# A graph-attention layer on 8 cores: ScalarE takes the negative parts out of PSUM, the lone rows' products stand together, the aggregate is copied by tile, and the mean's column is reduced inside the guard

## The chip, the cores and the metric

The kernel runs on all 8 cores of one Trainium2 chip, four on each of two dies, every core on its own 512 of the 4096 rows and without any exchange between them. The metric is the device time of the slowest core in microseconds, as the median of several executions. A profile shows one execution, core by core.

## The reference

Each of 4096 rows of 128 features is normalised and passed through a ReLU, then through one hyperbolic attention layer whose result is added to the input. Cut to what matters:

```python
h = maximum(layernorm(x), 0)
logx = arccosh(max(h[:, :1], 1 + EPS)) * h[:, 1:] / norm(h[:, 1:])      # logmap0
h_in = concat([0, logx @ W_gcn])                                         # exp and log maps in between cancel
hh = h_in @ W_att
e = hh @ a_att[:F] + (hh @ a_att[F:]).T
att = softmax(where(adj > 0, e, MASK_FILL), axis=1)                      # 4096 x 4096
emb = proj(elu(att @ hh))                                                # elu(v) = v if v > 0 else exp(v) - 1
out = x + expmap0(sigmoid(logmap0(emb)))
```

The score splits into a part of the row and a part of the neighbour, and a softmax over a row doesn't see the former. So a neighbour's weight is one number, and a row's result is a sum over its neighbours, divided by the sum of their weights. A row without any neighbour (a lone row) takes the mean over all rows.

## The kernel before

Every core works on all 4096 rows as 32 tiles of 128, with its own 512 rows first (4 tiles, OWN, in two halves of HALF = 2). The instructions of each engine stand in an order written out by hand, and semaphores tie the engines together; a `Chain` (`step`) makes VectorE wait for its own last instruction. While tiles come in, VectorE centres them, TensorE transposes and probes them, and ScalarE squares, scales and rounds them. For the sum over neighbours (L928), TensorE multiplies each tile's features, split into a high and a low half, by a mask of the edges, into `pAgg` (bank 0). The sum over all rows goes into two columns, `pMean` (L934, semaphore mean_made).

The change lies behind that, where nothing is left to stream:

- `guard` (L622 to L628) reduces the squares of some probes and sets `any_bad`, from which a flag is made that would start a second, general computation (turn 1). With these inputs that one isn't run.
- `finish` on ScalarE (L373) copies the aggregate from `pAgg` to `aggS` in two halves (L376, agg_ready), takes exponentials of the negative parts `m` (L381, ex_ready), one square (L384), then logarithms, a table load and the tanh of every tile into `sg` (L395).
- `outputs` on TensorE (L964): the mean's column times W2 (L966, mW_made); then, for each half, the products of two tiles of `aggS` with W2 (L972) and those of the lone rows, a single row `nrow` against a single row `mW` (L977), into one bank per half, `pOut[0]` and `pOut[1]` (banks 6 and 7); out_made follows each half.
- `epilogue` on VectorE (L758): the mean's column (L761, mcol_ready), the copy of its product (L763, mW_ready), `nrow` of both halves (L768), then for each half the reciprocal of the weights' sum (L774), `h` = product times reciprocal (L775) and its negative part `m` (L777, m_ready); for each half `e` = max(m - 1, h) with m the exponential (L782) and the squares of e (L754). A chain of small instructions gives each row's scale; the sums over (sg + 2) sg (L805) get a constant added (L808, s2_ready), GpSimd takes the power -1/2 of it (L263), and VectorE adds 1 to sg in the meantime (L809). The last steps are ech and esh from two exponentials (L818, L819), esh's scaling (L822), the result's first column (L825) and its rows (L827), stored in two DMAs.

Of the kernel before, what the change touches and what calls it, by code (L numbers as in the profile page):

```python
# [20 lines left out]
P = 128  # L21
N = 4096
F = 128
TILES = N // P
ROWS = N // CORES
OWN = ROWS // P
# [32 lines left out]
LEAST_SQUARE = 1e-30  # L59

# [21 lines left out]
def layer(nc, x, adj, weights, out):  # L82
# [3 lines left out]
    with ctx:  # L86
# [52 lines left out]
        rden, s1, s2 = (col(n, OWN) for n in ("rden", "s1", "s2"))  # L139
# [37 lines left out]
        summed, agg_ready, nrow_ready, out_made = sem("summed"), sem("agg_ready"), sem("nrow_ready"), sem("out_made")  # L177
        m_ready, ex_ready, e_ready, act_s1_ready = sem("m_ready"), sem("ex_ready"), sem("e_ready"), sem("act_s1_ready")
        length_ready, eroot_ready = sem("length_ready"), sem("eroot_ready")
        ez_ready, elw_ready, ef_ready, sg_ready = sem("ez_ready"), sem("elw_ready"), sem("ef_ready"), sem("sg_ready")  # L180
        s2_ready, einv_ready, n_ready, exp_ready = sem("s2_ready"), sem("einv_ready"), sem("n_ready"), sem("exp_ready")
        esh_ready = sem("esh_ready")
# [89 lines left out]
        def _(act):  # L272
# [139 lines left out]
        def _(dve):  # L412
# [200 lines left out]

            def bounds():
# [55 lines left out]

            run(statistics_of(0))
# [86 lines left out]
            def epilogue(turn):  # L758

                dve.wait_ge(mean_made, turn + 1)  # L760
                dve.tensor_reduce(mcol[:, :], pMean, AX.X, ALU.add).then_inc(mcol_ready, 1)  # L761
# [3 lines left out]
                for half in range(2):  # L765
                    own = slice(half * HALF * P, (half + 1) * HALF * P)
                    dve.wait_ge(agg_ready, 2 * turn + half + 1)
                    dve.tensor_scalar(nrow[:, own], aggS[0:1, own], 0.0, 1.0 / N, ALU.is_equal,  # L768
                                      ALU.mult).then_inc(nrow_ready, 1)
                for half in range(2):  # L770
# [4 lines left out]
                    step(dve.tensor_tensor(h[:, tiles, :], pOut[half],  # L775
# [265 lines left out]
```

## Time and profile before

| | us |
|---|---|
| median of 3 runs | 63.69 (63.63 to 64.26) |
| the profiled execution | 63.81 |
| its span, first to last instruction, slowest core | 61.9 |
| spans of the 8 cores | 61.2 to 61.9 |

The profiled execution took 1.9 us more than its span: what lies before the first and behind the last instruction. Every time in the rows counts from the start of the span of its core. Rows of the timeline name start and length, so that the length of an instruction (from its start to its end) and the distance to the next one are two different numbers: instructions on one engine overlap.

### The profile page before, as it was taken

Reading aid. Unit: us, or ns where it says so; the run is one execution under the profiler, and the core shown is the slowest. Engines: PE = TensorE matmul, PEld = TensorE weight load, DVE = VectorE, ACT = ScalarE, POOL = GpSimd, SP = SyncE. Lnnn points to the kernel's source line nnn. Section 1 sums busy time; section 2 is a strip of 40 time slices with the busy share of each in tenths; the row PEclk is TensorE's granted clock in tenths of the full one; section 3 lists DMA queues with packets and bytes.
Section 4 is the critical chain, followed back from the end, with each engine's and each line's share of the span. In section 5 each row is a group of like instructions: output and inputs, shape, how many; then the busy total and the mean of one; then the engine's idle time right before and its main releaser. Section 6 shows DMA issues by size and latency. Waiting matters only on the chain.

```text
span 61.9 us, 1034 instructions; the slowest of 8 cores (61.2 to 61.9 us)
## 1 busy us (share of the span) xinstructions
PE 41.2 (66%) x248; PEld 29.9 (48%) x248; DVE 48.2 (78%) x262; ACT 37.9 (61%) x143; POOL 7.6 (12%) x21
## 2 busy tenths in 40 slices
PE   0003949799999959999999999999999400000000
PEld 0003939699999959962344555444738300000000
DVE  0067399999989999999989999999965788492900
ACT  2506509398199986998959999997040345941000
POOL 5000099900000000300000300000000000016000
PEclk9999999999999999999999999999999855555555
DMA  0799999999999999999999940000000000000050
GB/s 0 185 143 282 267 344 262 208 161 159 156 180 164 161 159 169 164 164 180 172 175 161 167 77 0 0 0 0 11 0 0 0 0 0 0 0 0 11 167 19
DMA packets 2888, 6.92 MB, mean 112 GB/s; under 512 B 320, under 2 KB 832, under 8 KB 2880
## 3 DMA queue, kind: packets, MB, share of 16 engines
q0 software_dynamic: 1152, 4.19, 42.4%
q1 hardware_dynamic: 1584, 2.49, 15.1%
q10 hardware_dynamic: 144, 0.13, 0.6%
q8 instruction: 4, 0.07, 0.5%
q14 instruction: 4, 0.03, 0.3%
HBM read 10.75 MB, written 0.26 MB: 178 GB/s over the span
## 4 chain that ended last, share of the span: by engine, by line
DVE 45%; ACT 25%; PE 9%; DMA 7%; issue 4%; POOL 2%; SPq 1%; DVEq 0%; ACTq 0%
ACT sb_full L323 11%; DVE sb_stats L421 8%; DVE sb_z L425 7%; DMA sb_w_all<-weights 7%; ACT sb_arena L329 5%; PE bank L972 2%; PE bank L977 2%; ACT L392 2%; DVE sb_junk L805 2%; DVE sb_arena L611 2%; POOL sb_einv L263 2%; ACT sb_zT L292 2%; PE bank L885 2%; DVE sb_n L625 2%; PE bank L890 1%
## 5 line engine op out<-in xcount | busy, mean ns | idle before, releaser
L928 PE MATMUL bank<-sb_arena 128*128 128x512 bf16 x64 | 17.4, 424 | 0.0
L282 ACT ACTIVATE sb_arena<-sb_z 128x127 f32<-128x127 f32 x30 | 8.9, 298 | 5.2 <-DVE sb_z L425 5.2
L900 PEld LDWEIGHTS bank<-sb_probe,sb_zT 128*128 128x128 f32 x48 | 11.1, 333 | 0.0
L900 PE MATMUL bank<-sb_probe,sb_zT 128*128 128x24 f32 x48 | 10.5, 367 | 0.0
L421 DVE BATCH_NORM_STATS2 sb_stats<-sb_xs 128x6 f32<-128x128 f32 x32 | 7.6, 284 | 3.6 <-DMA sb_xs<-x 3.6
L323 ACT ACTIVATE sb_full<-sb_z,sb_gs 128x127 f32<-128x127 f32 x32 | 10.2, 389 | 0.2 <-DVE sb_gs L586 0.2
L928 PEld LDWEIGHTS bank<-sb_arena 128*128 128x128 f16 x64 | 6.2, 105 | 7.7 <-issue 1.9
L611 DVE TENSOR_SCALAR sb_arena<-sb_raw,sb_pw 128x512 bf16<-128x512 bf16 x32 | 9.6, 348 | 0.0
L885 PE MATMUL bank<-sb_idf,sb_z 128*128 128x128 f32 x32 | 8.8, 429 | 1.2 <-DVE sb_z L425 1.2
L425 DVE TENSOR_SCALAR sb_z<-sb_xs,sb_nmean 128x128 f32<-128x128 f32 x32 | 7.7, 286 | 0.1
L885 PEld LDWEIGHTS bank<-sb_idf,sb_z 128*128 128x128 f32 x32 | 6.8, 244 | 1.6 <-DVE sb_z L425 1.1
L602 DVE TENSOR_TENSOR sb_arena<-sb_full,sb_arena 128x508 f16<-128x508 f32 x8 | 5.5, 685 | 0.4
L282 ACT ACTIVATION_READ_ACCUMULATOR sb_arena<-sb_z 128x1 f32 x30 | 5.7, 190 | 0.0
L247 POOL DMA_DIRECT2D sb_raw<-adj x8 | 4.5, 597 | 6.3 <-DMA sb_xs<-x 6.3
L329 ACT ACTIVATE sb_arena<-sb_full 128x508 f16<-128x508 f32 x8 | 5.0, 622 | 0.2
L292 ACT ACTIVATE sb_zT<-bank 128x512 f32<-128x512 f32 (+1 forms) x8 | 4.6, 590 | 0.7 <-PE bank L885 0.7
L909 PE MATMUL bank<-sb_w_all 128*128 128x1 f32 x2 | 0.6, 349 | 5.6 <-DMA sb_w_all<-weights 5.6
L263 POOL TENSOR_TENSOR sb_einv<-sb_s,sb_minus_half 128x4 f32<-128x4 f32 x1 | 1.1, 1144 | 20.9 <-DVE sb_s L808 20.9
L909 PEld LDWEIGHTS bank<-sb_w_all 128*128 128x128 f32 x2 | 0.5, 314 | 5.6 <-issue 5.6
L257 POOL CAST sb_iqp<-sb_iq 128x16 f16<-128x16 f32 x2 | 0.6, 282 | 21.1 <-DVE sb_iq L594 21.1
L934 PEld LDWEIGHTS bank<-sb_iqp,sb_arena 128*128 128x128 f16 x64 | 2.4, 97 | 1.4 <-issue 0.5
L381 ACT ACTIVATE sb_m<-sb_m 128x256 f32<-128x256 f32 x2 | 0.8, 418 | 3.0 <-DVE sb_m L777 3.0
(133 smaller groups left out, 57.9 us busy)
## 6 DMA issues: line engine op xcount, KB each, us to landing
sb_raw<-adj POOLq DMA_DIRECT2D x8, 512.0 KB, 16.9
sb_xs<-x SPq DMA_DIRECT2D x7, 256.0 KB, 6.4
sb_w_all<-weights SPq DMA_DIRECT2D x1, 257.0 KB, 4.3
out<-sb_res SPq DMA_DIRECT2D x2, 128.0 KB, 2.3
sb_xs<-x ACTq DMA_DIRECT2D x1, 128.0 KB, 3.0
sb_xs<-x SPq DMA_DIRECT2D x1, 128.0 KB, 2.8
```

What stands on the lines that cost most here:

```text
L247: pool.dma_start(raw[:, n * AT:(n + 1) * AT, :].rearrange("p t i -> p (t i)"), adj[n]).then_inc(adj_in[n], 16)
L282: last = act.activation(zsq[:, t, 1:F], z[:, t, 1:F], ACT.Square, accum_out=s[:, t:t + 1])
L292: act.activation(kept[:, g % 2, :], pZT[g % 2][:, :], ACT.Copy).then_inc(zT_ready, 1)
L323: last = act.activation(full[:, n % BUFFERS, k, 1:F], z[:, t, 1:F], ACT.Copy, scale=gs[:, t:t + 1])
L329: act.activation(ghi[:, n * CT:(n + 1) * CT, 1:F], full[:, n % BUFFERS, :, 1:F], ACT.Copy).then_inc(hi_ready, 1)
L421: return dve.bn_stats(stats[:, t, :], xs[:, t, :])
L425: dve.tensor_scalar(z[:, t, :], xs[:, t, :], nmean[:, t:t + 1], 0.0, ALU.add, ALU.max).then_inc(z_ready, 1)
L602: dve.tensor_tensor(glo[:, tiles, 1:F], full[:, n % BUFFERS, :, 1:F], ghi[:, tiles, 1:F], ALU.subtract).then_inc(lo_ready, 1)
L611: dve.tensor_scalar(mask[:, t, :], raw[:, t, :], 0.0, pw2[:, t:t + 1], ALU.is_gt, ALU.mult).then_inc(masks_ready, 1)
L885: last = pe.transpose(pZT[g % 2][:, t * P:(t + 1) * P], z[:, g * GT + t, :], idf[:, :])
L900: last = pe.matmul(pProbe[t // (TILES // 2)][:, t % (TILES // 2), :], zT[:, g % 2, k * P:(k + 1) * P], probe[:, :], start=True, stop=True)
L928: return pe.matmul(pAgg[:, :], features, edges, start=start and t == 0, stop=stop and t == TILES - 1)
```

## The change

The mean's column is reduced in `guard`, behind its first reduction, and no longer at the head of `epilogue`. ScalarE copies the aggregate in four instructions, a tile each, and TensorE waits for each tile. TensorE takes the lone rows of both halves between the products of the first half and those of the second. VectorE makes the reciprocal and its negation, `nrden`, for both halves first. ScalarE reads the products in PSUM and writes Relu of the product times `nrden`, which is the negative part with its sign turned, two instructions a half, and takes exp of minus that. VectorE makes `h` only then: it waits for m_ready, so that the two engines don't read a bank together. Column 0 of `sg` is set once at the start to sqrt(F) - 1, so that (sg + 2) sg gives F - 1 there, and the sums run over all 128 columns without L808. At the end esh is made ahead of ech.

```diff
             def finish(turn):
                 act.wait_ge(summed, turn + 1)
-                for half in range(2):
-                    act.activation(aggS[:, half * HALF * P:(half + 1) * HALF * P],
-                                   pAgg[:, half * HALF * P:(half + 1) * HALF * P], ACT.Copy).then_inc(agg_ready, 1)
+                for t in range(OWN):
+                    act.activation(aggS[:, t * P:(t + 1) * P], pAgg[:, t * P:(t + 1) * P], ACT.Copy).then_inc(agg_ready, 1)
                 for half in range(2):
                     tiles = slice(half * HALF, (half + 1) * HALF)
+                    act.wait_ge(nrden_ready, 2 * turn + half + 1)
+                    for t in range(half * HALF, (half + 1) * HALF):
+                        last = act.activation(m[:, t, :], pOut[half][:, t - half * HALF, :], ACT.Relu,
+                                              scale=nrden[:, t:t + 1])
+                    last.then_inc(m_ready, 1)
                     act.wait_ge(m_ready, 2 * turn + half + 1)
-                    act.activation(m[:, tiles, :], m[:, tiles, :], ACT.Exp).then_inc(ex_ready, 1)
+                    act.activation(m[:, tiles, :], m[:, tiles, :], ACT.Exp, scale=-1.0).then_inc(ex_ready, 1)
...
             def guard():
...
                 step(dve.tensor_reduce(n2[:, :], probe_sq[:, :, :], AX.X, ALU.add))
+                mean_column(0)
                 step(dve.tensor_tensor(bad[:, :], pb[:, :], n2[:, :], ALU.is_gt))
...
             def epilogue(turn):
-                dve.wait_ge(mean_made, turn + 1)
-                dve.tensor_reduce(mcol[:, :], pMean, AX.X, ALU.add).then_inc(mcol_ready, 1)
                 dve.wait_ge(mW_made, turn + 1)
...
                     step(dve.reciprocal(rden[:, tiles], pOut[half][:, :, 0]))
+                    dve.tensor_scalar(nrden[:, tiles], rden[:, tiles], -1.0, None, ALU.mult).then_inc(nrden_ready, 1)
+                for half in range(2):
+                    tiles = slice(half * HALF, (half + 1) * HALF)
+
+                    dve.wait_ge(m_ready, 2 * turn + half + 1)
                     step(dve.tensor_tensor(h[:, tiles, :], pOut[half],
                                            rden[:, tiles].unsqueeze(2).to_broadcast([P, HALF, F]), ALU.mult))
-                    dve.tensor_scalar(m[:, tiles, :], h[:, tiles, :], 0.0, None, ALU.min).then_inc(m_ready, 1)
-                for half in range(2):
-                    tiles = slice(half * HALF, (half + 1) * HALF)
-
                     dve.wait_ge(ex_ready, 2 * turn + half + 1)
...
+                dve.wait_ge(counted, 1)
                 for t in range(OWN):
 
                     dve.wait_ge(sg_ready, OWN * turn + t + 1)
-                    last = dve.scalar_tensor_tensor(junk[:, t, 1:F], sg[:, t, 1:F], 2.0, sg[:, t, 1:F], ALU.add,
+                    last = dve.scalar_tensor_tensor(junk[:, t, :], sg[:, t, :], 2.0, sg[:, t, :], ALU.add,
                                                     ALU.mult, accum_out=s2[:, t:t + 1])
-                step(last)
-                dve.tensor_scalar(s2[:, :], s2[:, :], F - 1.0, None, ALU.add).then_inc(s2_ready, 1)
+                last.then_inc(s2_ready, 1)
+                dve.wait_ge(s2_ready, turn + 1)
                 dve.tensor_scalar(sg[:, :, 1:F], sg[:, :, 1:F], 1.0, None, ALU.add)
...
                 dve.wait_ge(exp_ready, turn + 1)
-                dve.tensor_tensor(ech[:, :], eep[:, :], een[:, :], ALU.add)
-                step(dve.tensor_tensor(esh[:, :], eep[:, :], een[:, :], ALU.subtract))
+                step.start(dve.tensor_tensor(esh[:, :], eep[:, :], een[:, :], ALU.subtract))
+                dve.tensor_tensor(ech[:, :], eep[:, :], een[:, :], ALU.add).then_inc(ech_ready, 1)
+                step.end()
...
-                dve.wait_ge(esh_ready, turn + 1)
+                dve.wait_ge(ech_ready, turn + 1)
                 dve.scalar_tensor_tensor(res[:, :, 0], ech[:, :], 0.5, xs[:, 0:OWN, 0], ALU.mult, ALU.add)
+                dve.wait_ge(esh_ready, turn + 1)
...
             def outputs(turn):
...
+                of_neighbours(0)
+                pe.wait_ge(mW_ready, turn + 1)
+                of_lone_rows(0).then_inc(out_made, 1)
+                of_lone_rows(1)
+                of_neighbours(1).then_inc(out_made, 1)
```

`of_neighbours(half)` holds the two products of `aggS` with W2 as before, with a wait for agg_ready ahead of each; `of_lone_rows(half)` holds the two of `nrow` with `mW`, behind a wait for nrow_ready. Ahead of everything VectorE runs `dve.memset(sg[:, :, 0], COUNTED).then_inc(counted, 1)`.

On TensorE the rows from the mean's product to the second out_made, before (bank6 and bank7 hold the products of the two halves):

```order
L966 MATMUL bank2<-sb_W2,sb_mcol 1x128 [waits mcol_ready]
L972 MATMUL bank6<-sb_W2,sb_aggS 128x128 [waits agg_ready]
L972 MATMUL bank6<-sb_W2,sb_aggS 128x128
L977 MATMUL bank6<-sb_mW,sb_nrow 128x128 [waits mW_ready,nrow_ready]
L977 MATMUL bank6<-sb_mW,sb_nrow 128x128
L972 MATMUL bank7<-sb_W2,sb_aggS 128x128 [waits agg_ready]
L972 MATMUL bank7<-sb_W2,sb_aggS 128x128
L977 MATMUL bank7<-sb_mW,sb_nrow 128x128 [waits mW_ready,nrow_ready]
L977 MATMUL bank7<-sb_mW,sb_nrow 128x128
```

and in the changed kernel, whose line numbers differ (L984, L989 and L997 stand for L966, L972 and L977):

```order
L984 MATMUL bank2<-sb_W2,sb_mcol 1x128 [waits mcol_ready]
L989 MATMUL bank6<-sb_W2,sb_aggS 128x128 [waits agg_ready] x2
L997 MATMUL bank6<-sb_mW,sb_nrow 128x128 [waits nrow_ready,mW_ready]
L997 MATMUL bank6<-sb_mW,sb_nrow 128x128
L997 MATMUL bank7<-sb_mW,sb_nrow 128x128 [waits nrow_ready]
L997 MATMUL bank7<-sb_mW,sb_nrow 128x128
L989 MATMUL bank7<-sb_W2,sb_aggS 128x128 [waits agg_ready] x2
```

The lone rows of bank7 moved ahead of its neighbours, and every product of neighbours has a wait of its own.

On VectorE the rows from the first out_made to the second half's e, before (L754 is a row's sum of squares and its read-out):

```order
L774 RECIPROCAL sb_rden<-bank6 128x2 [waits out_made]
L775 TENSOR_TENSOR sb_h<-bank6,sb_rden 128x256 [waits dve_step]
L777 TENSOR_SCALAR sb_m<-sb_h 128x256 [waits dve_step]
L774 RECIPROCAL sb_rden<-bank7 128x2 [waits out_made]
L775 TENSOR_TENSOR sb_h<-bank7,sb_rden 128x256 [waits dve_step]
L777 TENSOR_SCALAR sb_m<-sb_h 128x256 [waits dve_step]
L782 SCALAR_TENSOR_TENSOR sb_e<-sb_m,sb_h 128x256 [waits ex_ready]
L754 ISA sb_junk,sb_s1<-sb_e 128x127 [waits e_ready]
L754 ISA sb_s1 128x1
L754 ISA sb_junk,sb_s1<-sb_e 128x127
L754 ISA sb_s1 128x1
L782 SCALAR_TENSOR_TENSOR sb_e<-sb_m,sb_h 128x256 [waits ex_ready]
```

and in the changed kernel (L787 and L788 are the reciprocal and its negation, L793 h, L796 e, L769 the squares):

```order
L787 RECIPROCAL sb_rden<-bank6 128x2 [waits out_made]
L788 TENSOR_SCALAR sb_nrden<-sb_rden 128x2 [waits dve_step]
L787 RECIPROCAL sb_rden<-bank7 128x2 [waits out_made]
L788 TENSOR_SCALAR sb_nrden<-sb_rden 128x2 [waits dve_step]
L793 TENSOR_TENSOR sb_h<-bank6,sb_rden 128x256 [waits m_ready]
L796 SCALAR_TENSOR_TENSOR sb_e<-sb_m,sb_h 128x256 [waits ex_ready,dve_step]
L769 ISA sb_junk,sb_s1<-sb_e 128x127 [waits e_ready]
L769 ISA sb_s1 128x1
L769 ISA sb_junk,sb_s1<-sb_e 128x127
L769 ISA sb_s1 128x1
L793 TENSOR_TENSOR sb_h<-bank7,sb_rden 128x256 [waits m_ready]
L796 SCALAR_TENSOR_TENSOR sb_e<-sb_m,sb_h 128x256 [waits ex_ready,dve_step]
```

The first half's h stood ahead of the wait for the second out_made and now stands behind it; the minimum is gone, and each e waits for two semaphores.

## Rows read from the trace of the kernel before

**Rows 1.** Span and mean granted clock by core.

```profile
core 0: 61.9 us, clock 0.908
...
core 7: 61.9 us, clock 0.896
```

**Rows 2.** Timeline, core 7: start, length in us, instructions, [idle before, releaser].

```profile
43.49 0.94 PE L934 MATMUL bank<-sb_iqp,sb_arena 128*128 128x2 f16 x32
43.70 0.92 DVE L625 TENSOR_REDUCE sb_n<-sb_probe_sq 128x32 f32<-128x736 f32 x1
...
45.21 0.15 DVE L761 TENSOR_REDUCE sb_mcol<-bank 128x1 f32<-128x2 f32 x1
45.36 0.66 ACT L376 ACTIVATE sb_aggS<-bank 128x256 f32<-128x256 f32 x2 [2.33 <-PE bank L928]
...
45.41 0.38 PE L966 MATMUL bank<-sb_W,sb_mcol 128*1 128x128 f32 x2
...
45.80 0.71 PE L972 MATMUL bank<-sb_W,sb_aggS 128*128 128x128 f32 x4
...
46.03 0.47 DVE L768 TENSOR_SCALAR sb_nrow<-sb_aggS 1x256 f32<-1x256 f32 x2
```

**Rows 3.** Timeline, core 0: the same place.

```profile
45.11 0.66 ACT L376 ACTIVATE sb_aggS<-bank 128x256 f32<-128x256 f32 x2 [2.06 <-PE bank L928]
...
45.44 0.38 PE L966 MATMUL bank<-sb_W,sb_mcol 128*1 128x128 f32 x2 [0.36 <-DVE sb_mcol L761]
...
45.74 0.71 PE L972 MATMUL bank<-sb_W,sb_aggS 128*128 128x128 f32 x4
```

**Rows 4.** Timeline, core 7: VectorE from the second out_made on.

```profile
48.46 0.17 DVE L774 RECIPROCAL sb_rden<-bank 128x2 f32<-128x2 f32 x1 [0.32 <-PE bank L977]
48.66 0.42 DVE L775 TENSOR_TENSOR sb_h<-bank,sb_rden 128x256 f32<-128x256 f32 x1
49.12 0.29 DVE L777 TENSOR_SCALAR sb_m<-sb_h 128x256 f32<-128x256 f32 x1
49.33 0.42 DVE L782 SCALAR_TENSOR_TENSOR sb_e<-sb_m,sb_h 128x256 f32<-128x256 f32 x1
...
49.79 0.29 DVE L754 CUSTOM_DVE_ANT_0 sb_junk<-sb_e 128x127 f32<-128x127 f32 x1
...
50.21 0.42 DVE L782 SCALAR_TENSOR_TENSOR sb_e<-sb_m,sb_h 128x256 f32<-128x256 f32 x1
```

**Rows 5.** Groups by line, core 7, ScalarE: count, busy us, mean ns.

```profile
L323 ACT ACTIVATE sb_full<-sb_z,sb_gs 128x127 f32<-128x127 f32 x32 | 10.2, 389 | 0.2 <-DVE sb_gs L586 0.2
...
L292 ACT ACTIVATE sb_zT<-bank 128x512 f32<-128x512 f32 x6 | 3.6, 592 | 0.7 <-PE bank L885 0.7
...
L376 ACT ACTIVATE sb_aggS<-bank 128x256 f32<-128x256 f32 x2 | 0.7, 382 | 2.3 <-PE bank L928 2.3
```

**Rows 6.** Chain that ended last, core 7: start, length in us, what.

```profile
51.08 0.03 issue
51.11 0.02 DVEq L787
51.13 0.05 issue
...
55.28 0.02 issue
```

**Rows 7.** Timeline, core 7: the tail.

```profile
55.30 0.17 DVE L808 TENSOR_SCALAR sb_s<-sb_s 128x4 f32<-128x4 f32 x1
55.38 0.42 DVE L809 TENSOR_SCALAR sb_sg<-sb_sg 128x508 f32<-128x508 f32 x1
55.55 1.14 POOL L263 TENSOR_TENSOR sb_einv<-sb_s,sb_minus_half 128x4 f32<-128x4 f32 x1 [20.93 <-DVE sb_s L808]
...
57.26 0.17 DVE L818 TENSOR_TENSOR sb_ech<-sb_eep,sb_een 128x4 f32<-128x4 f32 x1 [0.37 <-ACT sb_een L400]
57.34 0.16 DVE L819 TENSOR_TENSOR sb_esh<-sb_eep,sb_een 128x4 f32<-128x4 f32 x1
...
57.81 1.13 DVE L827 SCALAR_TENSOR_TENSOR sb_res<-sb_sg,sb_esh,sb_xs 128x127 f32<-128x127 f32 x4
```

More of the change, by code:

```diff
@@ L59 @@
 LEAST_SQUARE = 1e-30
+COUNTED = F ** 0.5 - 1.0
 PROBE_ABS, PROBE_REL = 2.05, 3.6e-5
@@ L138, in layer @@
         h, m, e, sg, res, junk = (sb(n, [P, OWN, F]) for n in ("h", "m", "e", "sg", "res", "junk"))
-        rden, s1, s2 = (col(n, OWN) for n in ("rden", "s1", "s2"))
+        rden, nrden, s1, s2 = (col(n, OWN) for n in ("rden", "nrden", "s1", "s2"))
         X, Y, T, root = col("X", 3 * OWN), col("Y", OWN), col("T", OWN), col("root", 2 * OWN)
@@ L180, in layer @@
         ez_ready, elw_ready, ef_ready, sg_ready = sem("ez_ready"), sem("elw_ready"), sem("ef_ready"), sem("sg_ready")
+        counted = sem("counted")
         s2_ready, einv_ready, n_ready, exp_ready = sem("s2_ready"), sem("einv_ready"), sem("n_ready"), sem("exp_ready")
-        esh_ready = sem("esh_ready")
+        esh_ready, ech_ready = sem("esh_ready"), sem("ech_ready")
         res_ready, stored = sem("res_ready"), sem("stored")
@@ L612, in masks, with mean_column @@
                                   ALU.mult).then_inc(masks_ready, 1)
+            def mean_column(turn):
+                dve.wait_ge(mean_made, turn + 1)
+                dve.tensor_reduce(mcol[:, :], pMean, AX.X, ALU.add).then_inc(mcol_ready, 1)
             def bounds():
@@ L669, in run @@
                             parts.remove(p)
+            dve.memset(sg[:, :, 0], COUNTED).then_inc(counted, 1)
             run(statistics_of(0))
@@ L766, in epilogue @@
                     own = slice(half * HALF * P, (half + 1) * HALF * P)
-                    dve.wait_ge(agg_ready, 2 * turn + half + 1)
+                    dve.wait_ge(agg_ready, OWN * turn + (half + 1) * HALF)
                     dve.tensor_scalar(nrow[:, own], aggS[0:1, own], 0.0, 1.0 / N, ALU.is_equal,
@@ L823, in epilogue @@
                                          ALU.mult).then_inc(esh_ready, 1)
+                dve.wait_ge(ech_ready, turn + 1)
+                dve.scalar_tensor_tensor(res[:, :, 0], ech[:, :], 0.5, xs[:, 0:OWN, 0], ALU.mult, ALU.add)
                 dve.wait_ge(esh_ready, turn + 1)
-                dve.scalar_tensor_tensor(res[:, :, 0], ech[:, :], 0.5, xs[:, 0:OWN, 0], ALU.mult, ALU.add)
                 for t in range(OWN):
@@ L966, in outputs, with of_neighbours, of_lone_rows @@
                 pe.matmul(pMW, mcol[:, :], W2[:, :], start=True, stop=True).then_inc(mW_made, 1)
-                for half in range(2):
-                    pe.wait_ge(agg_ready, 2 * turn + half + 1)
+                def of_neighbours(half):
+                    for t in range(HALF):
+                        pe.wait_ge(agg_ready, OWN * turn + half * HALF + t + 1)
+                        own = slice((half * HALF + t) * P, (half * HALF + t + 1) * P)
+                        last = pe.matmul(pOut[half][:, t, :], aggS[:, own], W2[:, :], start=(half == 0 and t == 0),
+                                         stop=(half == 1 and t == HALF - 1))
+                    return last
+                def of_lone_rows(half):
+                    pe.wait_ge(nrow_ready, 2 * turn + half + 1)
                     for t in range(HALF):
                         own = slice((half * HALF + t) * P, (half * HALF + t + 1) * P)
-                        pe.matmul(pOut[half][:, t, :], aggS[:, own], W2[:, :], start=(t == 0), stop=False)
-                    pe.wait_ge(nrow_ready, 2 * turn + half + 1)
-                    pe.wait_ge(mW_ready, turn + 1)
-                    for t in range(HALF):
-                        own = slice((half * HALF + t) * P, (half * HALF + t + 1) * P)
-                        last = pe.matmul(pOut[half][:, t, :], nrow[:, own], mW[:, :], start=False,
-                                         stop=(t == HALF - 1))
-                    last.then_inc(out_made, 1)
+                        last = pe.matmul(pOut[half][:, t, :], nrow[:, own], mW[:, :], start=(half == 1 and t == 0),
+                                         stop=(half == 0 and t == HALF - 1))
+                    return last
+                of_neighbours(0)
[3 more added lines that the diff above has]
+                of_neighbours(1).then_inc(out_made, 1)
             outputs(0)
```

2 lines of the change are left out of this document (added).

## The prediction

> **What bounds the kernel now.** I read the spans of the cores first. The profiled execution took 63.81 us from outside, 1.9 us more than its span of 61.9 us, and it is 0.12 us above the median of the three runs, 63.69 us. Core 7, the slowest, and core 0 both span 61.9 us [rows 1], so two cores have to get shorter before the time does. I then followed the chain of work that ended last, backwards, on core 7. From 45.2 us to the end it is one thread that passes from engine to engine with gaps of 0.02 to 0.1 us; all that the change touches lies there. So the sum is made of start times in the timeline, of what starts a step and how long after that the next can start, and not of busy shares.
>
> The thread before has three pieces. First, VectorE finishes the guard's reductions and only then reduces the mean's column (L761), at 45.21 us. TensorE's small product of that column with W2 (L966) starts at 45.41 us and the output products (L972, L977) at 45.80 us [rows 2]. On core 0 ScalarE starts to copy the aggregate at 45.11 us, earlier than on core 7, but L966 waits until 45.44 us for the column, and the products start at 45.74 us [rows 3]. So on core 0 the mean's column sets that start, and on core 7, where the last sum over neighbours ends later, the 0.38 us copy of half the aggregate does. Cores 1 to 6 have the order of core 0. Second, when the last product has ended, VectorE starts the second half's reciprocal at 48.46 us and has a queue of its own: the second h, the second minimum, the first e, two squares, the second e at 50.21 us [rows 4]. ScalarE's exponentials are ready before VectorE comes to them. Third, the tail: L808 adds a constant, GpSimd takes a power, and the last rows of VectorE write the result [rows 7].
>
> **The change, part by part.** Before is set against after on the same core, minus being a gain.
>
> *Mean's column and aggregate by tile.* The column is now reduced right behind the guard's long reduction L625, which ends at 43.70 + 0.92 = 44.62 us; TensorE's sums for the mean end at 43.49 + 0.94 = 44.43 us [rows 2], so nobody waits for them there. L966 can follow the last sum over neighbours at once. The three guard instructions behind it start about 0.1 us later; whoever needs them (the flag) comes ten microseconds later, and that wait hides it. What is late next is ScalarE's copy. A copy of 256 columns out of PSUM takes 382 ns and one of 512 takes 592 ns, so a column costs 0.82 ns and one of 128 columns should take 382 - 105 = 277 ns [rows 5]. On core 7 the products start 0.06 us behind the end of the copy (45.36 + 0.38 = 45.74, 45.80), so after: 45.36 + 0.28 + 0.06 = 45.70, **-0.10**. On core 0: 45.11 + 0.34 = 45.45 against 45.74, **-0.29**. The four copies follow each other some 0.18 us apart, faster than a tile's product needs them (two take 0.71 us in L972's row, [rows 2]).
>
> *Lone rows together.* The same eight products stand in TensorE's queue, in the order half 0's neighbours, both halves' lone rows, half 1's neighbours. Nothing is removed. What could stall is the first lone row: it needs the copy of the mean's product (L763) and, behind that on VectorE, nrow of half 0 (L768), which starts 0.62 us behind L966 and takes less than the 0.47 us of its pair [rows 2], some 0.28 us; so nrow is there about 0.93 us behind L966. With L966 at about 45.32 us that is 46.25 us, and half 0's neighbours, 0.71 us long at most, last until about 46.35 us. It fits by 0.1 us: **0**, with +0.05 as its upper end.
>
> *Negative parts on ScalarE.* VectorE's minimum goes, two negated reciprocals come, and h moves behind both halves' reciprocals. That move is the costly part. Before, the first half's reciprocal, h and minimum ran while TensorE still worked on the second half's products; now only its reciprocal and negation do, and VectorE stands idle until the second out_made. From the start of the second reciprocal, by the steps of [rows 4]: before, reciprocal 0.20, h 0.46, minimum 0.21, first e 0.46, two squares 0.42, so the second e starts at 1.75 us. After: reciprocal 0.20, negation 0.08 (the distance between two small independent rows, 57.26 to 57.34 in [rows 7]), first h 0.46, first e 0.46, squares 0.42, second h 0.46: 2.08 us. **+0.33**. ScalarE is not the limit there: the second pair of Relus may start at 0.40 us, and an instruction of 127 columns with a scale per partition took 389 ns, and 32 of them 10.2 us, 0.32 us each [rows 5], so the pair ends at 0.40 + 0.32 + 0.39 = 1.11 us where the second h wants it at 1.62, and its exponential has from there until the second e at 2.08. Cover left: 0.5 us. The two e now wait for two semaphores each instead of one; the own step comes last, and I take 0 for that, with +0.16 as the other end (next item).
>
> *Constant out of the tail.* L808 leaves the chain: the last sum over sg ends at 55.28 us [rows 6], L808 starts at 55.30 us and took 0.17 us, then GpSimd starts at 55.55 us [rows 7]; without L808 and its 0.02 us GpSimd can start 0.19 us earlier: **-0.19**. The first sum over sg now waits for two semaphores, `counted` and sg_ready. In the chain such a place, L790 behind ScalarE's L384, has 0.03 + 0.02 + 0.05 = 0.10 us between end and start, with an extra queue instruction in it, where the single wait ahead of L808 costs 0.02 us [rows 6]. I take **+0.08**, with 0 as the other end. The memset at the start lies in VectorE's wait for the first x and costs nothing; without that cover it would be one small instruction, under 0.2 us.
>
> L809, the addition of 1, moves forward with L808's removal and now runs from 55.30 us, GpSimd's power from 55.36 us. Before, the power started inside L809 (55.38 to 55.80 us) and ended 0.89 us behind it [rows 7]. The row can't tell whether the power worked through L809 or stood until L809 ended. If it stood, the gain of the power is that of L809, 0.08 instead of 0.19 us. Since the power's span begins inside L809, I take the full gain and keep 0.08 as the bound.
> The Trainium skill, page "SBUF — State Buffer", section "Who interferes with whom", says that a VectorE tensor_scalar in a two-port mode and a GpSimd instruction exclude each other: whichever came first holds the shared ports for its whole length. By that rule the constant's removal is worth 0.08 us, and it speaks against this part of the change.
>
> *Order of esh and ech.* Before, from the start of ech at 57.26 us to the first row of the result at 57.81 us is 0.55 us [rows 7]. After, esh is first, its scaling starts 0.20 us behind it, the result's rows 0.20 us behind that, and the two ech instructions fill gaps: 0.40 us. **-0.15**.
>
> **Sum.** Core 7: -0.10 + 0.33 + 0.08 - 0.19 - 0.15 = -0.03 us. Core 0: -0.29 + 0.33 + 0.08 - 0.19 - 0.15 = -0.22 us. The time is that of the slowest core, and both kinds stood at 61.9 us, so the execution shown would become 63.81 - 0.03 = 63.78 us, or 63.59 us where no core is late. Set against the median and taken halfway, -0.13: **63.55 us**. A measurement of this kernel can't tell much under 1% (0.64 us) from no change, and every term here is smaller than that.
>
> **Rivals.**
> 1. *Slower: the waits in pairs.* VectorE's two e wait for ex_ready and for their own step. If each pays what L790 pays, 0.08 us, the loop grows by 0.16 us, and where the slowest core is like core 7 the sum turns to +0.13: 63.82 us. For it: L790. Against it: there the later signal came from another engine, here it is VectorE's own. It decides once the rest of the sum is above -0.16, so on core 7 but not on core 0.
> 2. *GpSimd stands behind VectorE's addition.* The tail then gives 0.08 instead of 0.19 us, and the sum halfway is -0.02: 63.67 us. For it: the power takes 1.14 us for 4 columns and its span covers the rest of L809 [rows 7]. Against it: it starts without regard to L809.
> This is what the Trainium skill's rule on the shared ports ("SBUF — State Buffer") would make of it.
> 3. *Faster.* `counted` was set long ago and costs nothing, and the slowest core is one whose TensorE is not late: -0.22 - 0.08 = -0.30: 63.39 us.
> 4. *ScalarE takes the negative parts and becomes the limit.* The Relu pair would have to take 0.51 us more than by the nearest row, which was read out of SBUF and not PSUM [rows 5], before the cover is gone. At twice the row for both, 0.27 us go beyond the cover, and -0.13 + 0.27 = +0.14: 63.83 us. Against it: a copy out of PSUM costs no more a column than the row shows.
>
> **How the numbers follow.** Forecast 0.45, rival 1 0.15, rival 2 0.20, rival 3 0.15, rival 4 0.02, and 0.03 for something else. The bounds: all good ends, -0.30 and the TensorE start somewhat better, reach 63.3 us; all bad ends on a core 7 (+0.13 + 0.11 + 0.05) reach 63.98 us. Both ends get little more for the choice of the slowest core: 63.2 to 64.0 us. Faster by over 1% (below 63.05 us) needs more than all good ends, 0.06; slower by over 1% (above 64.33 us) needs rival 4 at far more than that or something unseen, 0.05; within 1% 0.89.
>
> **What would show it.** In the changed kernel's trace: the column's reduction before 45 us, and the output products 0.3 us behind ScalarE's first copy; an idle VectorE between the first negation and the second reciprocal; about 2.1 us from the second reciprocal to the second e, with m_ready there earlier; the power's length, which stays at 1.14 us if it works through the addition and grows by about 0.1 us if it stands; 0.40 us from esh to the first result row. The prediction is wrong if the first half's h runs before the second out_made after all, or if a Relu out of PSUM takes much over 0.4 us.

## The result, and the profile after

The changed kernel took 63.32 us (median of 20 runs, 63.00 to 64.12) beside 63.87 us for the kernel before on the same chip (20 runs, 63.63 to 64.33): a ratio of 0.9906 [0.9885, 0.9927]. The forecast was 63.55 us in a range of 63.2 to 64.0. So the time lies inside the range and within 1%, 0.23 us below the forecast: 0.55 us were gained (0.47 to 0.73 by the interval), where the sum promised 0.03 to 0.22. Here and below a ratio, with its 95% interval in brackets, is taken from fast executions alone, so it is not the exact quotient of the two medians beside it.

The profiled execution took 63.06 us. Its slowest core is core 2, whose last sum over neighbours ends late, as core 7's did in the kernel before; core 0 is one of the others. Spans and granted clocks (the share of its full clock that the chip granted TensorE), to be set beside [rows 1]:

```profile
core 0: 60.8 us, clock 0.906
...
core 2: 61.2 us, clock 0.898
```

The timeline of core 2 from the mean's column to the second half's e (start, length in us, engine, line, instruction, number of instructions, idle time before it and who ended it) answers to [rows 2] and [rows 4]. L984, L989 and L997 stand for L966, L972 and L977:

```profile
44.36 0.16 DVE L625 TENSOR_REDUCE sb_mcol<-bank 128x1 f32<-128x2 f32 x1
...
44.95 0.38 PE L984 MATMUL bank<-sb_W,sb_mcol 128*1 128x128 f32 x2
45.05 0.79 ACT L380 ACTIVATE sb_aggS<-bank 128x128 f32<-128x128 f32 x4 [2.32 <-PE bank L946]
...
45.39 0.71 PE L989 MATMUL bank<-sb_W,sb_aggS 128*128 128x128 f32 x4
...
46.03 1.15 PE L997 MATMUL bank<-sb_mW,sb_nrow 1*128 1x128 f32 x8
...
46.98 0.17 DVE L788 TENSOR_SCALAR sb_nrden<-sb_rden 128x2 f32<-128x2 f32 x1
47.11 0.71 PE L989 MATMUL bank<-sb_W,sb_aggS 128*128 128x128 f32 x4
47.18 0.63 ACT L385 ACTIVATE sb_m<-bank,sb_nrden 128x128 f32<-128x128 f32 x2 [1.34 <-DVE sb_nrden L788]
...
47.86 0.17 DVE L787 RECIPROCAL sb_rden<-bank 128x2 f32<-128x2 f32 x1 [0.71 <-PE bank L989]
...
48.14 0.42 DVE L793 TENSOR_TENSOR sb_h<-bank,sb_rden 128x256 f32<-128x256 f32 x1
...
48.59 0.42 DVE L796 SCALAR_TENSOR_TENSOR sb_e<-sb_m,sb_h 128x256 f32<-128x256 f32 x1
...
49.93 0.42 DVE L796 SCALAR_TENSOR_TENSOR sb_e<-sb_m,sb_h 128x256 f32<-128x256 f32 x1
```

The column is reduced before TensorE has finished the neighbours, and the products start 0.34 us behind ScalarE's first copy (45.05 to 45.39). VectorE stands idle for 0.71 us ahead of the second reciprocal (47.86), and from there to the second e at 49.93 it is 2.07 us. The eight lone rows stand as one block between the two groups of four.

The tail on core 2, to be set beside [rows 7] (L824 stands for L809, the addition of 1; L267 is GpSimd's power):

```profile
53.86 0.29 DVE L820 SCALAR_TENSOR_TENSOR sb_junk<-sb_sg 128x128 f32<-128x128 f32 x1 [0.80 <-ACT sb_sg L403]
54.09 0.29 DVE L820 SCALAR_TENSOR_TENSOR sb_junk<-sb_sg 128x128 f32<-128x128 f32 x1
...
55.00 0.42 DVE L824 TENSOR_SCALAR sb_sg<-sb_sg 128x508 f32<-128x508 f32 x1
55.05 1.28 POOL L267 TENSOR_TENSOR sb_einv<-sb_s,sb_minus_half 128x4 f32<-128x4 f32 x1 [20.67 <-DVE sb_junk L820]
...
56.89 0.16 DVE L833 TENSOR_TENSOR sb_esh<-sb_eep,sb_een 128x4 f32<-128x4 f32 x1 [0.37 <-ACT sb_een L408]
...
57.28 1.14 DVE L844 SCALAR_TENSOR_TENSOR sb_res<-sb_sg,sb_esh,sb_xs 128x127 f32<-128x127 f32 x4
```

The power now starts almost with the addition, 0.05 us behind it instead of 0.17, and its span is 1.28 us instead of 1.14.

To compare kernels, the thread is cut at events that every core has: **A**, the start of ScalarE's copy of the aggregate; **P**, the first output product; **T**, the second half's reciprocal; **e**, the second e; **th**, the first tanh; **pw**, GpSimd's power; **en**, the instruction behind it on VectorE; **r**, the first result row. The pieces, in us, agree on the cores of one kernel within 0.03 us, except where the table or the lines below it name a core; the last column is read by itself.

| kernel | A to P | P to T | T to e | e to th | th to pw | pw to en | en to r | A to r |
|---|---|---|---|---|---|---|---|---|
| before | 0.64 (core 7: 0.43) | 2.67 | 1.75 | 3.43 | 1.89 | 1.18 | 1.08 | 12.63 (12.45) |
| after | 0.33 | 2.48 | 2.07 | 3.43 | 1.69 | 1.31 | 0.92 | 12.23 |
| order of products alone | 0.64 | 2.54 (core 5: 2.47) | 1.75 | 3.43 | 1.89 | 1.18 | 1.08 | 12.50 |
| mean's column alone | 0.44 | 2.67 | 1.75 | 3.43 | 1.89 | 1.18 | 1.08 | 12.44 |
| after, minimum back | 0.33 | 2.48 | 1.75 | 3.43 | 1.69 | 1.31 | 0.92 | 11.91 |
| after, addition on ScalarE | 0.33 | 2.48 | 2.07 | 3.43 | 1.69 | 1.07 | 0.92 | 11.99 |
| both, and full rows | 0.33 | 2.22 | 1.75 | 3.43 | 1.69 | 1.07 | 0.92 | 11.41 |
| the same, e ahead of a square | 0.33 | 2.22 | 1.54 | 3.43 | 1.68 | 1.07 | 0.93 | 11.21 |
| before, products 0.34 us later | 0.97 | 2.67 (core 6: 2.95, core 7: 2.77) | 1.75 | 3.43 | 1.89 | 1.18 | 1.08 | 12.97 |

On cores whose last sum over neighbours ends late, A to P is shorter, and A to r with it. With the order of products alone A to P is 0.53 us on core 3 and 0.44 us on cores 5 and 6 (A to r 12.40, 12.23 and 12.30). In the last row it is 0.73 us on core 2 and 0.66 us on core 5 (A to r 12.73 and 12.66); there A to r is 13.24 us on core 6 and 13.06 us on core 7.

So the thread became 0.40 us shorter on a core such as core 0 (predicted 0.22), and 0.22 us on the late kind, such as core 7 of the kernel before (predicted 0.03). Both miss by the same 0.18 to 0.19 us, and most of that lies in one piece: P to T, in which the products run, was to stay at 2.67 us and fell to 2.48.

### The profile page after: what moved, and what is told of

The parts are those of the page before. It is cut to its first block, busy times and chain, and to the rows that moved or that the text cites. A ratio compares the mean times of both kernels' runs of the same rounds, so it can differ in the third digit from the quotient of the medians.

```text
span 61.2 us, 1043 instructions; the slowest of 8 cores (60.6 to 61.2 us)
## 1 busy us (share of the span) xinstructions
PE 40.6 (66%) x248; PEld 29.7 (49%) x248; DVE 47.9 (78%) x262; ACT 39.1 (64%) x149; POOL 7.8 (13%) x21
## 4 chain that ended last, share of the span: by engine, by line
PE 44%; DVE 31%; DMA 7%; ACT 6%; issue 3%; POOL 2%; SPq 1%; DVEq 0%; ACTq 0%
PE bank L946 27%; DVE sb_stats L429 8%; DVE sb_z L433 7%; DMA sb_w_all<-weights 7%; PE bank L903 5%; PE bank L918 4%; PE bank L952 2%; PE bank L989 2%; POOL sb_einv L267 2%; ACT L400 2%; DVE sb_junk L820 2%; PE bank L997 2%; DVE sb_e L796 1%; PE bank L908 1%; DVE sb_res L844 1%
## 5 line engine op out<-in xcount | busy, mean ns | idle before, releaser
L267 POOL TENSOR_TENSOR sb_einv<-sb_s,sb_minus_half 128x4 f32<-128x4 f32 x1 | 1.3, 1279 | 20.7 <-DVE sb_junk L820 20.7
L952 PE MATMUL bank<-sb_iqp,sb_arena 128*128 128x2 f16 x64 | 2.3, 163 | 0.0
```

What stands on the lines that cost most here:

```text
L952: last = pe.matmul(pMean, G[:, t, part, :], iqp[:, t, :], start=(t == 0 and part == 0), stop=(t == TILES - 1 and part == 1))
```

## The experiments

After the result a theory was set against rivals. **Theory:** TensorE pays 0.2 us each time its weights (the operand loaded ahead of a product) change between 1 row (`nrow` is one partition) and 128 rows; the new order has two such changes instead of three. **Rival:** the order costs nothing, and P to T shrank because the products start earlier, away from the stretch in which the granted clock falls. A second rival, put down for run 1, blames the waits by tile. The other runs put the remaining terms to the test one by one. The edits below are cut to what matters and partly put in short words.

**1. The order of the products alone** (everything else as before):

```diff
-  neighbours 0, lone rows 0, neighbours 1, lone rows 1
+  of_neighbours(0); of_lone_rows(0); of_lone_rows(1); of_neighbours(1)
```

> The kernel before with only TensorE's order changed: half 0's neighbours, the lone rows of both halves, half 1's neighbours; aggregate copied in halves, minimum on VectorE, mean's column behind the guard as before. Theory (each change between 128-row and 1-row weights costs TensorE 0.2 us): from the first product of neighbours to the second reciprocal 2.66 us becomes 2.47 us, and the time falls by 0.2 us, to 0.997 of the kernel before. Rival (the shorter products of the changed kernel come from the waits by tile, not from the order): the stage stays at 2.66 us and the time is the same.

Measured: 63.68 beside 63.86 us, 0.9977 [0.9948, 1.0006]; the time alone decides nothing, the trace does. Core 0:

```profile
45.31 0.71 PE L971 MATMUL bank<-sb_W,sb_aggS 128*128 128x128 f32 x4
...
46.04 1.12 PE L979 MATMUL bank<-sb_mW,sb_nrow 1*128 1x128 f32 x8
...
47.10 0.71 PE L971 MATMUL bank<-sb_W,sb_aggS 128*128 128x128 f32 x4
...
47.85 0.17 DVE L774 RECIPROCAL sb_rden<-bank 128x2 f32<-128x2 f32 x1
```

From 45.31 to 47.85 it is 2.54 us, 0.13 less than before, with the products where they were before. Here the mean's column is still late, so the lone rows wait about 0.07 us for `nrow`; on core 5, where `nrow` is in time, it is 2.47 us. The order is worth 0.19 us, the theory's number. Both rivals fall as an account of it: the products start where they did before, and no wait by tile is in this kernel.

Where the 0.19 us lie is seen in single records of the kernel before, core 7, each taken from a short window (a product of these four-byte numbers is two records; a row is the last record of one group or the first of the next):

```profile
46.23 0.28 PE L972 MATMUL bank<-sb_W,sb_aggS 128*128 128x128 f32 x1
46.44 0.37 PE L977 MATMUL bank<-sb_mW,sb_nrow 1*128 1x128 f32 x1
...
46.87 0.27 PE L977 MATMUL bank<-sb_mW,sb_nrow 1*128 1x128 f32 x1
47.07 0.38 PE L972 MATMUL bank<-sb_W,sb_aggS 128*128 128x128 f32 x1
```

Inside a group the records follow each other by 0.11 us (46.65, 46.76, 46.87). At a change it is 0.21 us (46.23 to 46.44) and 0.20 us (46.87 to 47.07), and once more 0.21 us to the second record (46.44 to 46.65): two gaps that are 0.1 us too long, so 0.2 us a change. A change of the bank alone cost nothing: in the changed kernel the records on both sides of it, between the lone rows of the two halves, are 0.11 us apart (46.46 and 46.58 on core 2). The product that follows the whole block, with 128-row weights (L983, L1009 in the changed kernel), shows the same: it starts 0.20 us behind the last lone row's record before (48.15 to 48.35, core 7) and 0.11 us behind the last neighbours' one after (47.55 to 47.66, core 2).

**2. Products in turn, tile by tile**: seven changes instead of three, in the kernel before. All products stand behind waits for both halves of the aggregate and of `nrow`, so they also start later: A to P is 1.23 to 1.53 us.

```diff
+  pe.wait_ge(agg_ready, 2 * turn + 2); pe.wait_ge(nrow_ready, 2 * turn + 2); pe.wait_ge(mW_ready, turn + 1)
+  for half in range(2):
+      for t in range(HALF):
+          last = neighbours(half, t); last = lone_row(half, t)
+      last.then_inc(out_made, 1)
```

> The kernel before with TensorE's products by tile: neighbours, lone row, neighbours, lone row, all behind a wait for both halves of the aggregate and of nrow. Theory (0.2 us at each change between 128-row and 1-row weights): seven changes instead of three, so from the first product to the second reciprocal 2.67 us becomes 3.4 to 3.5 us. Rival (the cost is per bank or per wait): 2.67 us or less, since only one wait is left.

A single execution took 67.22 us, beside 63.94. Core 2, first the granted clock by microsecond (stretch, length, busy share and count of PE, PEld, DVE, ACT and POOL, clock, DMA share, GB/s), then the records in pairs:

```profile
47.00:48.00 1.00, 1.00 (x6) 0.76 (x6) 0.07 (x1) 0.00 (x0) 0.00 (x0) 1.00 0.00 0
48.00:49.00 1.00, 1.00 (x5) 0.76 (x6) 0.81 (x3) 0.08 (x1) 0.00 (x0) 0.82 0.00 0
49.00:50.00 1.00, 1.00 (x4) 0.64 (x3) 0.00 (x0) 0.33 (x1) 0.00 (x0) 0.50 0.00 0
```

```profile
47.82 0.49 PE L973 MATMUL bank<-sb_W,sb_aggS 128*128 128x128 f32 x2
48.24 0.48 PE L974 MATMUL bank<-sb_mW,sb_nrow 1*128 1x128 f32 x2
48.65 0.79 PE L973 MATMUL bank<-sb_W,sb_aggS 128*128 128x128 f32 x2
49.37 0.79 PE L974 MATMUL bank<-sb_mW,sb_nrow 1*128 1x128 f32 x2
```

At full clock every pair of records takes 0.42 us where it takes 0.22 us inside a group: 0.2 us a change again. The expectation for the whole stretch was missed nevertheless (4.01 us on this core, up to 5.86 on others), because the granted clock fell from 1.00 to 0.50, from 2.4 to 1.2 GHz, before the products were done; from there a pair takes 0.72 us. On seven cores it fell while the lengthened products ran. On core 1 it fell with the first of them:

```profile
45.72 0.76 PE L973 MATMUL bank<-sb_W,sb_aggS 128*128 128x128 f32 x2 [0.82 <-DVE sb_nrow L768]
```

```profile
46.00:47.00 1.00, 1.00 (x4) 0.69 (x3) 0.00 (x0) 0.00 (x0) 0.00 (x0) 0.50 0.00 0
```

On all eight cores TensorE had stood idle for 0.82 us ahead of the products. This second cost is of the rival's kind, a lower clock under the products, and the next run looks for it where only the start is later. But core 1's fall, 1.5 us behind A where every profile of the kernel before has 3.2 us or more, is not explained by products that run later; why it came so early stays open, and this is one execution.

**3. Everything before, products 0.34 us later**: an additional VectorE product of 256 columns ahead of the mean's column.

```diff
+  dve.tensor_tensor(junk[:, 0:HALF, :], xs[:, 0:HALF, :], xs[:, 0:HALF, :], ALU.mult)
   dve.tensor_reduce(mcol[:, :], pMean, AX.X, ALU.add)
```

> The kernel before with one more instruction of VectorE (a product of 256 columns that nobody reads) ahead of the mean's column, so that TensorE's last products start about 0.35 us later. Theory (TensorE's clock falls 3.2 to 6 us after the aggregate's copy starts, and the later the products end, the more cores have it fall inside them): on one or more of the eight cores the stretch from the first product to the second reciprocal is longer than 2.67 us, and the time grows by more than the added 0.35 us, by 0.5 us or more. Rival (the products end ahead of the fall in nearly all executions): 2.67 us on all cores and a time 0.35 us longer, 1.0055.

Measured: 64.15 beside 63.74 us, 1.0064 [1.0031, 1.0097], which is +0.20 to +0.62 us. Six cores keep 2.67 us from P to T; two show the fall of the clock inside the products. Core 6, the stretch of the fall and the products:

```profile
48.00:49.00 1.00, 1.00 (x7) 0.77 (x5) 0.59 (x2) 0.34 (x1) 0.00 (x0) 0.75 0.00 0
```

```profile
47.56 0.71 PE L973 MATMUL bank<-sb_W,sb_aggS 128*128 128x128 f32 x4
48.20 0.99 PE L978 MATMUL bank<-sb_mW,sb_nrow 1*128 1x128 f32 x4
49.23 0.17 DVE L775 RECIPROCAL sb_rden<-bank 128x2 f32<-128x2 f32 x1 [0.60 <-PE bank L978]
```

The last four records take 0.99 us here at a mean clock of 0.75. So 0.34 us later suffices for the fall to catch the products on some cores; whether the time pays more than the 0.34 us, as the expected 0.5 us or more would have it, the interval can't tell.

**4 and 5. The kernel before, in two more executions** (no edit), to see whether the fall ordinarily lies inside the products already.

> The kernel before once more, for its profile alone. Theory (the fall of TensorE's clock sometimes catches the last products, which is where the rest of the gain comes from): among the 16 cores of this and the next run one or two have a stretch from the first product to the second reciprocal over 2.67 us, with a granted clock that falls inside it. Rival: 2.66 to 2.67 us on all of them, as in the first profile.

> As b1_before_again: a second profile of the kernel before, with the same two expectations.

Measured: 63.94 and 63.69 us. All 16 cores have 2.66 to 2.67 us from P to T. In the three profiles of this kernel, the first one included, the earliest falls of the clock stand 0.05 us ahead of the second reciprocal, at it, and 0.08 us behind it. The products are over by then, so an earlier start saves nothing in these profiles: the rival explains no part of what the thread gained.

**6. The mean's column alone ahead of the guard** (kernel before):

```diff
   step(dve.tensor_reduce(n2[:, :], probe_sq[:, :, :], AX.X, ALU.add))
+  mean_column(0)
```

> The kernel before with only the mean's column moved into the guard. Theory: on a core whose TensorE is not late, L966 starts 0.33 us earlier, and the products then wait for the copy of half the aggregate: 45.11 + 0.38 + 0.06 = 45.55 us instead of 45.74 us on core 0, a gain of 0.2 us; on a core like core 7 none. Time 0.997 to 1.000 of the kernel before. Rival (more than the products' start hangs on it, and the part of the gain that the steps don't account for, 0.15 us, comes from here): 0.995 or less.

Measured: 63.59 beside 63.86 us, 0.9962 [0.9933, 0.9990]; A to P falls from 0.64 to 0.44 us. The copy by tile gives the other 0.11 us, down to 0.33.

**7. The changed kernel with the minimum back on VectorE**: no Relu, no negation, h again behind its own half's reciprocal.

```diff
-  act.activation(m[:, t, :], pOut[half][:, t - half * HALF, :], ACT.Relu, scale=nrden[:, t:t + 1])
+  dve.tensor_scalar(m[:, tiles, :], h[:, tiles, :], 0.0, None, ALU.min).then_inc(m_ready, 1)
```

> The changed kernel with the negative parts back on VectorE (h and minimum in the first loop, no Relu on ScalarE, no negated reciprocal); all else as changed. Theory (ScalarE's part is a loss, because the first half's h no longer runs under TensorE): from the second reciprocal to the second e 2.07 us becomes 1.75 us, and the time is 0.32 us under that of the changed kernel, about 63.0 us, 0.986 of the kernel before. Rival (that stage is not what the gain or loss hangs on, and the Relu on ScalarE is part of the gain): the same time as the changed kernel or more, 0.991 or above.

Measured: 63.12 beside 63.86 us, 0.9905 [0.9868, 0.9941]. In time it can't be told from the changed kernel, and the 0.986 that was expected lies just below the interval; in the trace it is 0.32 us shorter. Core 1, from the second reciprocal to the second e, 1.76 us:

```profile
47.97 0.17 DVE L781 RECIPROCAL sb_rden<-bank 128x2 f32<-128x2 f32 x1
...
49.73 0.42 DVE L789 SCALAR_TENSOR_TENSOR sb_e<-sb_m,sb_h 128x256 f32<-128x256 f32 x1
```

**8. The changed kernel with the addition of 1 on ScalarE**, into a tile of its own, behind the last tanh:

```diff
-  dve.tensor_scalar(sg[:, :, 1:F], sg[:, :, 1:F], 1.0, None, ALU.add)
+  act.activation(sg1[:, :, 1:F], sg[:, :, 1:F], ACT.Copy, bias=1.0).then_inc(sg1_ready, 1)
```

> The changed kernel with the addition of 1 to sg taken from VectorE and made by ScalarE into another buffer, while GpSimd takes its power. Theory (the power stands until VectorE's addition ends): the power's span falls from 1.28 us to about 0.9 to 1.0 us, and the time by 0.3 us against the changed kernel, 0.986 of the kernel before. Rival (the power works through the addition, and its longer span in the changed kernel has another cause): the span stays at 1.14 to 1.28 us and the time at that of the changed kernel, 0.991.

Measured: 63.11 beside 63.86 us, 0.9886 [0.9846, 0.9926]. Core 1:

```profile
54.73 0.63 ACT L408 ACTIVATE sb_sg<-sb_sg 128x508 f32<-128x508 f32 x1
...
55.11 1.04 POOL L268 TENSOR_TENSOR sb_einv<-sb_s,sb_minus_half 128x4 f32<-128x4 f32 x1 [20.42 <-DVE sb_junk L823]
```

Beside ScalarE's addition the power takes 1.04 us (0.9 to 1.0 was expected), against 1.28 us beside VectorE's: 0.24 us of it were waiting for VectorE. In time this kernel can't be told from the changed one either.

**9. Both edits, and weights of 128 rows for the lone rows**: `nrow` and `mW` become tiles of 128 partitions, of which all but the first are zero.

```diff
-  sb("mW", [1, F]), sb("nrow", [1, ROWS])
+  sb("mW", [P, F]), sb("nrow", [P, ROWS])
+  pool.memset(mW[:, :], 0.0); pool.memset(nrow[:, :], 0.0)
```

> The changed kernel with three edits: the negative parts back on VectorE, the addition of 1 on ScalarE, and the lone rows' products with weights of 128 rows (nrow and mW hold 128 rows of which all but the first are zero) instead of 1 row. Theory (TensorE pays 0.2 us at each change between 1-row and 128-row weights): with one kind left, from the first product to the second reciprocal 2.47 us becomes about 2.07 us; the three edits together shorten the stretch from the end of VectorE's last low half to the first result row from 14.30 us to 13.98 - 0.24 - 0.40 = 13.34 us, and the time to 0.979 of the kernel before. Rival (the cost comes from changing the operand, the bank or the wait, not the number of rows): 2.47 us stays, 13.74 us, 0.985.

Measured: 62.63 beside 63.94 us, 0.9786 [0.9744, 0.9828]. Core 0:

```profile
45.34 0.71 PE L989 MATMUL bank<-sb_W,sb_aggS 128*128 128x128 f32 x4
45.52 0.58 DVE L783 TENSOR_SCALAR sb_nrow<-sb_aggS 1x256 f32<-1x256 f32 x2
...
45.94 1.13 PE L997 MATMUL bank<-sb_mW,sb_nrow 128*128 128x128 f32 x8
...
46.91 0.61 PE L989 MATMUL bank<-sb_W,sb_aggS 128*128 128x128 f32 x4
...
47.55 0.17 DVE L789 RECIPROCAL sb_rden<-bank 128x2 f32<-128x2 f32 x1
```

At the second change nothing is left: the last lone row's record and the first neighbours' one are 0.11 us apart, and the last four records take 0.61 us instead of 0.71. The two records by themselves:

```profile
46.80 0.28 PE L997 MATMUL bank<-sb_mW,sb_nrow 128*128 128x128 f32 x1
46.91 0.28 PE L989 MATMUL bank<-sb_W,sb_aggS 128*128 128x128 f32 x1
```

At the first change 0.60 us still pass from the first neighbours to the first lone row (45.34 to 45.94), where it was 0.64 us. P to T is 2.22 us and not the 2.07 that was expected. By the trace the lone rows now wait for `nrow`, whose instructions begin only at 45.52 us: the first of them starts 0.15 us behind the end of `nrow`'s first instruction on all eight cores, as on the seven cores of run 1 that waited. No run took that wait alone away, so at this change the price is not shown to be gone.

**10. The same, with the second e ahead of the first half's second square:**

```diff
-      last = squares_of(s1, e, half * HALF, (half + 1) * HALF - half)
+      if half == 0:
+          squares_of(s1, e, 0, 1)
+  squares_of(s1, e, 1, HALF); squares_of(s1, e, HALF, OWN - 1)
```

> The kernel of e6_full_rows with one more edit: VectorE makes the second half's e before the square of the first half's second tile. Theory (VectorE's queue sets the second e, ScalarE's exponential is ready 0.3 us earlier): from the second reciprocal to the second e 1.75 us becomes about 1.54 us, and the time falls by 0.2 us against e6_full_rows. Rival (the exponential or the squares end last): the e starts earlier, but the step after it does not, and the time stays.

Measured: 62.06 beside 63.94 us, 0.9733 [0.9695, 0.9770], the fastest version, ahead of both kernels. Core 0:

```profile
47.48 0.17 DVE L789 RECIPROCAL sb_rden<-bank 128x2 f32<-128x2 f32 x1
...
49.02 0.42 DVE L797 SCALAR_TENSOR_TENSOR sb_e<-sb_m,sb_h 128x256 f32<-128x256 f32 x1
```

From T to e it is 1.54 us, as expected. The thread is 1.42 us shorter than before, the time 1.88 us; the other 0.46 us are not accounted for.

**11. The changed kernel once more**, beside the last two:

> The changed kernel itself once more. The stages of its trace sum to a gain of 0.40 us against the kernel before, the first timing gave 0.55 us. Theory (the rest is the spread of the earlier stages over the executions): the same stage lengths, and a ratio between 0.991 and 0.996. Rival (something outside the changed stages gains 0.15 us): 0.991 or less again, with the end of VectorE's last low half earlier than before on all cores.

Measured: 63.47 beside 63.94 us, 0.9919 [0.9886, 0.9952], within the 0.991 to 0.996 that was expected if the surplus over the thread is spread of the executions; all pieces of the thread as in the first profile.

## Why the prediction was right, and where it was not

**Bound and sum.** One thread from A to the end, with the mean's column in front of it on most cores and ScalarE's copy on the late one: that held. What was late next was ScalarE's copy, as foreseen. The sum promised -0.22 us on core 0 where -0.40 came, and -0.03 us on the late kind where -0.22 came. That the time itself lies so near the forecast is in part luck: the forecast took 0.13 us off a median of three runs, 63.69 us, and the kernel before measured 63.87 us this time. The gain of 0.55 us is more than the 0.30 us of all good ends together. Three slips change nothing in this: core 4 spans 61.9 us as well, 63.69 - 0.13 is 63.56, and a doubled pair of Relus (0.71 us more) would go 0.20 us beyond the cover of 0.51, not 0.27.

**Mean's column and copy by tile:** predicted -0.29 (core 0) and -0.10 (late core), measured -0.31 and -0.10 (0.64 and 0.43 to 0.33). Run 6 gives the parts, -0.20 and -0.11.

**Lone rows together: this step failed.** It was set at 0, "Nothing is removed", with +0.05 as its upper end; it gave -0.19 us, as much as the whole sum was off; what the other terms missed cancels. The eight products were counted and their order was looked at only for a wait, not for what lies between two products. The bound from below was missing, although the trace held it: the single records shown with run 1 are of the kernel before. Runs 1, 2 and 9 show the price from three sides: one change less, four more, and at one place the change without its price.
The Trainium skill, page "TensorEngine Tiling (Array Packing)", section "Key Properties", says that a switch of the tiling mode, not only of the tile, drains TensorE. The gaps of 0.2 us at changes between 1-row and 128-row weights and their absence with 128 rows agree with it; that a weight of one row is such a mode is an inference that no row here proves.

**Negative parts on ScalarE:** predicted +0.33, measured +0.32 (1.75 to 2.07), and run 7 takes it back. The steps were those foreseen: h and the minimum had run beside TensorE's second half, and now VectorE idles there for 0.71 us. Rival 4 did not come: the Relu pair takes 0.63 us out of PSUM, against 0.71 us by the row it was estimated from. Rival 1 did not either: the first e starts 0.45 us behind its h (48.14 to 48.59), and what followed an h of this size before started 0.46 us behind it [rows 4].

**Constant out of the tail:** predicted -0.19 by itself and +0.08 for the wait on `counted`. Neither number came. GpSimd starts 0.20 us earlier, as foreseen, but its power grows from 1.14 to 1.28 us, so the net is -0.07 us: the bound of -0.08, which is rival 2, was right, and the value that was chosen was wrong. Run 8 shows the mechanism: without VectorE's addition beside it the power takes 1.04 us. The argument for the full gain, that the span begins inside the addition, proves nothing, since a held instruction begins its span too.
The Trainium skill's rule that was weighed here (page "SBUF — State Buffer", section "Who interferes with whom") fits: the power ends about 0.9 us behind the addition's end in both kernels, and it shortens when the addition leaves VectorE. That the addition runs in a two-port mode, as the rule asks, no row shows. The power isn't held over its whole overlap either; it grows by 0.10 us beside 0.25 us of overlap and by 0.24 beside 0.37, so by these lengths 0.13 to 0.15 us of it get done first.
The wait on `counted` is there, and it is hidden: the chain of core 2 shows the additional queue instruction,

```profile
53.77 0.03 issue
53.80 0.02 DVEq L819
53.82 0.04 issue
53.86 1.11 DVE sb_junk L820 x8
```

and the first sum starts 0.50 us behind the first tanh's start instead of 0.43. The second sum then follows in 0.23 us instead of 0.29, because VectorE waits for every tanh anyway. The two errors, +0.08 that is 0 and -0.19 that is -0.07, nearly cancel. The first of them is half of rival 3; its other half, a slowest core that is not late, did not come, though its 63.39 us stand nearest to the time.

**Order of esh and ech:** predicted -0.15, measured -0.16 (1.08 to 0.92).

**From the thread to the time.** The thread accounts for 0.40 of the 0.55 us in the first measurement, whose interval leaves 0.40 out; the repeated one has 0.47 us, and its interval (0.31 to 0.73) takes it in. About 0.1 us may lie behind the first result row: from there to the end of the span the mean of the 8 cores is 4.08 us before (4.11 and 4.08 us in runs 4 and 5) and 3.95 and 3.98 us in the two profiles of the changed kernel. The order of the products alone gives 3.98 as well, the mean's column alone 4.12. But the changed kernel with the minimum back gives 4.01 and run 9 gives 4.04, and the cores of one execution differ by 0.2 to 0.7 us there, so the difference is not clear of the spread. What gained the rest of the time was not tried and stays open; the fall of the clock does not explain it, since runs 4 and 5 show no product of the kernel before caught by it.

## What to carry to other kernels

Where an order of matrix products is changed, count the changes in the shape of the weights, not only the products: single records beside each other give the price, here 0.2 us a change, and at one change zeros in the unused rows removed it. A span on GpSimd that begins beside a VectorE instruction is no proof that it works; compare its length with and without the neighbour, and bound the gain by the neighbour's end. Work that is moved off the busiest engine is paid for if it was hidden beside another engine's work where it stood.

## What the runs showed of the hardware

- A change between 1-row and 128-row weights cost TensorE two gaps that were 0.1 us too long each (0.20 to 0.21 us instead of 0.11), at full clock, whichever way it went; a change of the bank alone cost nothing.
- GpSimd's power of four columns took 1.04 us with no VectorE addition beside it, 1.14 us with 0.25 us of one beside it and 1.28 us with 0.37.
- The granted clock fell to 0.50 in the middle of products that ran only 0.34 us later than usual, on two of eight cores. With seven changes of weights and a later start it fell inside or at the head of the products on all eight, and P to T went from 2.67 to 4.01 us and more: a cost that no count of instructions shows.
- An additional wait showed 0.07 us between tanh and sum, and cost nothing, since VectorE waited for ScalarE again at the next tile.
